# Attention, FFN, attention, FFN on eight cores: the value products of a quad of heads in one block of the head loop

**Trace summary.** How to read it: one execution, slowest core, us unless ns; L and a number is a source line. 1 busy time by engine, 2 the same in 40 slices (tenths; PEclk the granted TensorE clock), 3 DMA queues, 4 the chain that set the end, 5 groups by cost and what they waited for, 6 DMA issues and landing times.

```text
span 105.0 us, 1800 instructions; the slowest of 8 cores (103.7 to 105.0 us)
## 1 busy us (share of the span) xinstructions
PE 98.9 (94%) x546; PEld 76.0 (72%) x546; DVE 80.9 (77%) x212; ACT 71.4 (68%) x143; POOL 47.4 (45%) x61
## 2 busy tenths in 40 slices
PE   5799999999989999999999999988999999999990
PEld 2357676665758868778888888836888888897990
DVE  4358999777984689999494949963779999996951
ACT  5548697879861399988576674963189999664410
POOL 7771889999429102984040404130000999700000
PEclk9999999999999999999999999999999999999998
DMA  2889999999999791009699999999990000000001
GB/s 45 167 214 306 281 359 307 364 331 356 346 309 348 214 300 62 6 20 367 239 307 339 240 318 321 298 323 337 328 357 9 6 0 0 0 0 0 0 0 50
DMA packets 6778, 21.46 MB, mean 204 GB/s; under 512 B 881, under 2 KB 1778, under 8 KB 6770
## 3 DMA queue, kind: packets, MB, share of 16 engines
q1 hardware_dynamic: 6626, 21.23, 63.0%
q10 hardware_dynamic: 144, 0.13, 0.5%
HBM read 21.23 MB, written 0.13 MB: 203 GB/s over the span
## 4 chain that ended last, share of the span: by engine, by line
PE 88%; DMA 3%; ACT 2%; POOL 2%; DVE 1%; issue 1%; SPq 0%; POOLq 0%
PE ps L1036 35%; PE ps L1059 15%; PE ps L1076 5%; PE ps L1048 5%; PE ps L893 5%; PE ps L925 4%; PE ps L880 4%; DMA mem<-in_mem 3%; PE ps L838 2%; POOL k_bd L421 2%; PE ps L861 1%; PE ps L945 1%; PE ps L937 1%; PE ps L907 1%; PE ps L1101 1%
## 5 line engine op out<-in xcount | busy, mean ns | idle before, releaser
L348 POOL TENSOR_TENSOR w_lo<-raw,w_hi 128x512 fp32r<-128x512 f32 x19 | 33.1, 1766 | 38.5 <-ACT w_hi L445 38.5
L445 ACT ACTIVATE w_hi<-raw 128x512 fp32r<-128x512 f32 x48 | 27.4, 627 | 0.0
L348 DVE TENSOR_TENSOR w_lo<-raw,w_hi 128x512 fp32r<-128x512 f32 x33 | 25.5, 818 | 0.1
L1036 PE MATMUL ps<-w_hi,hT_hi 128*128 128x512 f32 (+2 forms) x52 | 22.2, 426 | 0.0
L1036 PE MATMUL ps<-w_lo,hT_hi 128*128 128x512 f32 (+2 forms) x52 | 20.4, 393 | 0.0
L746 DVE SCALAR_TENSOR_TENSOR arena<-arena,rout,ps 128x96 f32<-128x96 f32 (+10 forms) x59 | 15.2, 321 | 6.0 <-ACT arena L542 5.8
L1059 PE MATMUL ps<-w_down,unitT 128*128 128x256 f32 (+1 forms) x72 | 17.1, 381 | 0.0
L1036 PE MATMUL ps<-w_hi,hT_lo 128*128 128x512 f32 (+2 forms) x52 | 16.2, 392 | 0.0
L1059 PEld LDWEIGHTS ps<-w_down,unitT 128*128 128x128 f32 (+1 forms) x72 | 13.0, 190 | 1.7 <-issue 0.3
L542 ACT ACTIVATE arena<-ps,rstd 128x512 f32<-128x512 f32 (+1 forms) x13 | 8.7, 685 | 7.9 <-PE ps L1036 7.9
L624 DVE TENSOR_REDUCE neg_max<-ps 128x2 fp32r<-128x512 f32 x16 | 10.6, 688 | 2.5 <-PE ps L880 2.5
(11 more groups left out here) (166 smaller groups left out, 139.7 us busy)
## 6 DMA issues: line engine op xcount, KB each, us to landing
raw<-in_weights SPq DMA_DIRECT2D x26, 512.0 KB, 8.9
w_down<-in_weights SPq DMA_DIRECT2D x13, 512.0 KB, 9.5
late<-in_late SPq DMA_DIRECT2D x1, 224.0 KB, 5.1
proj<-in_proj ACTq DMA_DIRECT2D x1, 131.0 KB, 3.3
x<-in_x SPq DMA_DIRECT2D x1, 128.0 KB, 3.1
mem<-in_mem SPq DMA_DIRECT2D x1, 128.0 KB, 3.3
out_x<-x SPq DMA_DIRECT2D x1, 128.0 KB, 1.7
gather<-in_gather SPq DMA_DIRECT2D x1, 72.0 KB, 11.1
```

The costliest lines, as they stand in the source:

```text
L348: eng.tensor_tensor(piece("lo", j, p), piece("raw", j, p), piece("hi", j, p).bitcast(F32), ALU.subtract).then_inc(lo_done[who], 1)
L445: high = Splitter(act, "A", lambda o, i: act.activation(o, i, ACT.Copy))
L1036: m = pe.matmul(o, rows_part[:, k, :], weights_part[:, slot, b, k * UNITS:k * UNITS + n], start=(i == 0), stop=(i == len(steps) - 1))
```

**Timings so far.**

- time, median of 2 runs: 106.8 us (106.06 to 107.55)
- profiled execution, its own time: 106.79 us
- its span, slowest core (1): 105.0 us
- spans of the 8 cores: 103.7 to 105.0 us
- granted TensorE clock, all cores: 0.997 to 1.000
- busy in the span: TensorE, its weight loads: 98.9 us, 76.0 us
- busy: VectorE, ScalarE, GpSimd: 80.9, 71.4, 47.4 us
- chain that ended last: TensorE's share: 88%
- 14.0 to 26.5 us (most of the head loop): TensorE, VectorE, ScalarE: 12.48, 10.33, 10.55 us of 12.5
- 26.5 to 30.3 us: TensorE, VectorE, ScalarE: 3.32, 3.70, 2.75 us of 3.8

**Task.**

```python
x = x + _L0_xattn_ref(_layernorm(x), ctx_2048, mask, mask, Wq, bq, Wk, bk, Wv, bv)
x = x + _L0_ffn_ref(_layernorm(x), ...)       # 16 experts, top 4, and a shared one
x = x + _L1_xattn_ref(_layernorm(x), ctx_2048, mask_BxS2_bk0)
x = x + _L1_ffn_ref(_layernorm(x), ...)       # 32 experts, top 8

def _L0_xattn_ref(target, source, target_mask, source_mask, Wq, bq, Wk, bk, Wv, bv):
    SIZE, HEADS, HEAD_DIM = 128, 16, 8
    q = jnp.einsum('oc,bct->bot', Wq, target) + bq[None, :, None]
    k = jnp.einsum('oc,bcs->bos', Wk, source) + bk[None, :, None]
    v = jnp.einsum('oc,bcs->bos', Wv, source) + bv[None, :, None]
    ...                                        # split into 16 heads of 8
    dot = jnp.einsum('bhdt,bhds->bhts', q, k) / math.sqrt(HEAD_DIM)
    mask = target_mask[:, :, :, None] * source_mask[:, :, None, :]
    dot = mask * dot - (1.0 - mask) * NEG
    amap = jax.nn.softmax(dot, axis=-1) * mask
    out = jnp.einsum('bhts,bhds->bhdt', amap, v)
    return out.reshape(b, HEADS * HEAD_DIM, t)
```

**Change tried.** Let m = i - 5 and v = m - 2. Before, `values` for one half s was called in the steps i = 8, 10, 12 and 14, that is `values(0,0)`, `values(0,1)`, `values(1,0)` and `values(1,1)`. Now both halves of a quad are called one after the other, in the steps i = 10 and i = 14. The third and fourth quad, after the loop, stay as they are. The matmuls and their operands are the same; the two that seed the PSUM banks (line 920) stand in `values(0,0)` and move with it from step 8 to step 10.

```diff
                 v = m - VALUES_LAG
-                if v > 0 and v % PAIR:
-                    values(*unit_of(v)[:2])
+                if v > 0 and v % PER == PER - 1:
+                    for s in range(KT):
+                        values(v // PER, s)
                 stay_warm(WARM_EARLY.get(i, 0), 3)
```

**Outcome.** Change in run time: +0.88%.

| | before | after |
|---|---|---|
| time, median | 107.14 us | 107.99 us |
| ratio to before | | 1.0088 (1.0068 to 1.0107) |
| profiled execution: span of the slowest core | 105.0 us | 105.6 us |
| median span of a die | 103.9 us, 103.9 us | 104.7 us, 104.8 us |
| granted TensorE clock | 0.997 to 1.000 | 1.000 |

The change costs 0.9%, about 0.94 us of 107.14 by the timed runs. One of the 40 runs after took 119.69 us, with the cores of one die at a lower granted clock, and is not in the ratio. The forecast was 108.0 us, 1.2 us over the 106.8 us known then.

A forecast was written before the change was run, and what follows sets the result against it. It took TensorE as on the chain nearly throughout, tightly coupled to VectorE and ScalarE; 0.8 + 0.57 = 1.4 us later, less borders and small slacks 1.2 us, over 106.8 us gave 108.0 us, range 106.8 to 109.1.

The forecast's parts named there:

- The time of step 8 can't be used: Head loop, step 8: loses 0.89 us of work, but step 10's first scores still wait for maximum 8, ending near 18.75.
- Step 10 makes units 6 and 7 0.8 us later: Head loop, step 10: starts about when it did, carries 0.89 us more, so units 6 and 7 come some 0.8 us later.
- The room of step 12 is spent waiting for ScalarE: Head loop, step 12: its room goes into waiting for ScalarE; the third quad's q2 comes about 0.8 us later.
- Step 14 carries 0.57 us more: Head loop, step 14: 0.57 us more work ahead of unit 15's first scores, whose maximum the last q2 needs.
- A run saves nothing inside it, only at its borders: Values blocks: 0.57 us alone, 0.56 each in three; two borders less give back about 0.4 us.
- borders and small slacks: End of the attention: whatever these give back lowers the delay from 1.4 us to 1.2 us.
- The FFN passes the delay on: Behind the attention: the FFN is TensorE's and passes on the delay, 1.2 us.

**Why the prediction was right, and which of its terms were off.**

In what follows step i of the head loop is the one with the first scores of unit i. Maximum i is VectorE's maximum over them, and exp m is ScalarE's exponential of the second scores of unit m, five steps later. q2 is ScalarE's copy of the queries of four units joined to their maxima, without which the second scores of those units can't start. A block is the value products of four heads for one half of the columns, and a run is two or three blocks directly behind each other. Places in time are distances from the first matmul of the projection of the values (line 967), medians of the 8 cores.

The main cause: the change moves TensorE's work out of two stretches in which TensorE then only waits, and puts it into two stretches in which the end of the attention waits for TensorE. The kernel got slower by the factor 1.0088 (1.0068 to 1.0107); from the projection of the values, which is ahead of the change, to the first FFN matmul it takes 21.20 us instead of 20.11. Merging the first quad's values alone gave 0.73 of these 1.09 us, merging the second's alone 0.32.

That the time came out at 107.99 us, so near the forecast of 108.0, is in part luck. The forecast added 1.2 us to 106.8 us, the median of two runs; the kernel before has a median of 107.14 us, 0.3 us more, and the change costs 0.94 us by the timed runs, about 0.3 us less. The two errors cancel.

**"The time of step 8 can't be used": right, and the largest part.** The forecast said that the first scores of step 10 would wait for VectorE's maximum 8, which VectorE begins late because it is busy with the deviations. They started at 6.08 us, before the change at 6.07, though TensorE had reached the first scores of unit 9 1.07 us sooner. With the deviations put one maximum later, maximum 8 began at 3.66 us instead of 5.33, the changed kernel's FFN began 0.91 us sooner, and the same move in the kernel before gave 0.10 us.

**"Step 10 makes units 6 and 7 0.8 us later": right in kind, slightly too large.** The first scores after the run came 0.76 us later, and so did exp 6; the third quad's q2 came 0.67 us later. Step 10 carried 0.32 us for the two matmuls that seed the PSUM banks and 0.43 us for a second block more, not 0.32 + 0.57 = 0.89 us.

**"The room of step 12 is spent waiting for ScalarE": right.** The q2 of the third quad follows exp 6, a weight copy of 0.62 us and exp 7 without a gap. With the second quad's values taken out of step 12 and merged in step 14, and nothing else changed, this q2 came only 0.10 us sooner. With that weight copy moved behind q2 in the kernel before, and the values left alone, it came 0.02 us sooner, because TensorE's join of the maxima arrives just when exp 7 does. With both moved it came 0.60 us sooner than with the copy moved alone, so the whole block was gained.

**"Step 14 carries 0.57 us more": right in kind, too large.** The longer run costs 0.43 us, its second block; q2 of the third quad is 0.67 us late and the first scores of unit 15, behind the run, 1.09 us. Why the end feels it was only half seen. The forecast named the maximum of unit 15, on which the last q2 depends. A kernel with the run behind that unit's first scores had them 1.10 us sooner than the changed kernel, and the last q2 at the same 14.41 us: the last exponential ahead of q2, whose scores still stood behind the run, arrives together with the maximum. Two paths of equal length lead through step 14.

**"A run saves nothing inside it, only at its borders": wrong, and the one reading of a row that failed.** The forecast took a row of three blocks in 1.69 us for 0.56 us a block. In the changed kernel a run of two blocks takes 1.00 us, so the second costs 0.43. The three blocks at the end of the attention are no measure of a run. Their last products need the last exponential, and ScalarE ended that at 29.12 us, in the midst of the run from 28.07 to 29.80; the last four records of the run start at 29.18 us and later. Timeline of the kernel before, core 1, from the start of the span:

```profile
27.06 2.06 ACT L479 ACTIVATE arena<-ps 128x512 f32<-128x512 f32 x4 [0.32 <-PE ps L893]
...
28.07 1.73 PE L925 MATMUL ps<-arena,v_pad 128*32 128x256 f32 x24
```

The borders gave no gain, where the forecast had named 0.4 us for two: the first matmul behind the emptied step 8 was no longer held up, but the time behind it became waiting. The whole sum by the traces is 0.89 + 0.57 = 1.46 us of moved work, less 2 x 0.14 us inside the runs, less 0.09 us that q2 of the third quad made good, which gives 1.09. The forecast had 1.4 us less about 0.2 us for borders and small slacks. Its deduction was nearly of the right size, but for a reason that was not the right one.

**"The FFN passes the delay on": right.** 1.09 us at its start, 1.07 us at the end of the span.

The Trainium skill, in "TensorEngine Tiling (Array Packing)", section "Key Properties", states that a change of the tiling mode drains TensorE. The trace agrees with it in direction: the value products are matmuls of 128x32, and the first matmul of 128x128 behind a block takes 0.43 us where one of line 880 elsewhere takes 0.23, and a block alone takes 0.57 us where a second one in the same run adds 0.43. That the drain is the cause of these differences no run here isolates.

**What to carry to other kernels.**

When work is moved inside a tightly woven loop, ask of the place it leaves what the engine would do instead: if the next thing there waits for another engine (here for a maximum behind VectorE's deviations, and for an exponential behind a weight copy), the time freed is worth nothing until that wait is moved too. A row that shows the length of a run is a price only if nothing in the run waited; compare its end with the end of what feeds it. Two paths that arrive together must both be shortened before the end moves: for q2 of the third quad one gave 0.10 us, the other 0.02 us, both 0.60.

**What had not been expected of the hardware.**

A second block of four 128x32 products directly behind a first costs 0.43 us instead of 0.57 us (two runs of 1.00 us, the same on all 8 cores). TensorE's busy time in the kernel before looked fuller than it was: from 14.0 to 26.5 us of the slowest core's span it was shown busy 12.47 of 12.50 us with 92 matmuls, and after the change 10.87 us with 85, though the change adds and removes none. The 1.6 us are more than the 1.09 us of the loss; how much of the rest is work saved inside the runs and at their borders, and how much is waiting that the long matmul spans of before covered, was not separated. The Trainium skill, in "Perfetto Trace Analysis", section "Identifying the Most-Contended Engine", states that the busy share of matmuls is no good measure of how close TensorE is to its roofline, and points, beside the work done, to the busy share of the weight loads; the trace agrees, since those were busy 7.84 of the same 12.50 us before.
